# An encoder layer on one core: the opening's weight loads in groups, its preparation in pieces, pixels from two queues

### Which function is being tuned?

```python
h = concat([patches(x) @ W.T + b, txt], axis=1)              # 32 x 816 x 64
n = layernorm(h)
q, k, v = n @ Wq + bq, n @ Wk + bk, n @ Wv + bv
h = h + softmax(q @ k.T / 8) @ v
f = layernorm(h)
p = softmax(relu(f @ r_w1 + r_b1) @ r_w2 + r_b2)             # 6 experts
top_w, top_i = top_k(p, 2); share = softmax(top_w)
e = relu(relu(f @ e_w1 + e_b1) @ e_w2 + e_b2) @ e_w3 + e_b3  # every expert
h = h + sum(share * e[top_i])
```

### What does the change do?

All loads before were counted on `weights_loaded` and all preparation on `prep_filled` and `prep_copied`; now each group has a semaphore. The two weights that form the query product come first, with the first expert matrix; the other 17 loads go behind image 1. The twelve loads of `raw_b3` become two. Pixels of images 1 and 2 are halved between SyncE and ScalarE as those of image 0 were. ScalarE runs one small activation early (`warm`). The preparation stands as thirteen functions, five on TensorE and eight on VectorE, at places of their own in the second step. The bank tables of all steps and the orders of most are new as well: the same instructions in another order.

```diff
@@ sync @@
-            load_image(Step(0))
+            load_image(Step(0), range(1))
             sp.wait_ge(raw_zeroed, 1)
...
+            load_image(Step(0), range(1, BAND))
...
+            load_text(Step(0))
+            sp.wait_ge(consts_made, N_ZEROED)
+            load_first_weight(query_loaded, raw_first[0:D, QC:QC + D], Wq)
...
+            load_first_weight(first_loaded, raw_first[D:D + 1, EC:NF], e_b1.rearrange("(o e) h -> o (e h)", o=1))
...
-                for e in range(E_):
-                    row = (h * E_ + e) * TT
-                    load(raw_b3[row:row + TT, h * D:(h + 1) * D], e_b3[e:e + 1].broadcast_to([TT, D]))
...
+                    row = h * E_ * TT
+                    load(raw_b3[row:row + E_ * TT, h * D:(h + 1) * D], e_b3.unsqueeze(1).broadcast_to([E_, TT, D]))
 
             def body(S):
+                if 0 < S.at < RING:
+                    load_text(S)
                 if Step(S.at + 1).runs("X"):
-                    load_image(Step(S.at + 1))
-                if S.runs("X"):
+                    load_image(Step(S.at + 1), range(BAND))
+                if S.at == 0:
+                    load_weights()
+                if S.at >= RING and S.runs("X"):
                     load_text(S)
@@ tensor @@
             def fill_1(S):
-                prepare(S)
+                prepare_query(S)
+                prepare_first(S)
+                prepare_score(S)
+                prepare_expert(S)
                 patches_turned(S)
                 norm1_turned(S, 0)
                 norm1_turned(S, 1)
                 embed(S)
                 query(S)
+                prepare_bias(S)
@@ scalar @@
+            act.activation(warm[:, :], center[D:D + 1, 0:1], ACT.Copy)
...
+            def load_half(S):
+
+                b = S.image("X") + 1
+                rows = x[b, 0].rearrange("(t r p) (c w) -> r c t p w", t=TT, p=PATCH, w=2 * PATCH)
+                for i in range(BAND):
+                    for t in range(TT // 2, TT):
+                        act.dma_start(pixels[i * n:(i + 1) * n, b, t, :].rearrange("c (p w) -> c p w", p=PATCH),
+                                      rows[i, :, t]).then_inc(pixels_loaded[b], 16)
...
             def fill_0(S):
+                load_first(S)
                 patches_copy(S)
+                load_half(S)
 
             def fill_1(S):
+                load_half(S)
                 double1(S)
                 patches_copy(S)
                 high1(S, 0)
@@ vector @@
+            def prepare_router(S):
                 dve.wait_ge(weights_loaded, 16 * N_LOADS)
...
+            def prepare_spread(S):
+                dve.wait_ge(weights_loaded, 16 * N_LOADS)
...
             def fill_1(S):
-                prepare(S)
+                prepare_eyes(S)
                 total1(S)
+                prepare_turned(S)
+                prepare_first(S)
+                prepare_score(S)
                 variance1(S)
+                prepare_expert(S)
                 low1(S, 0)
+                add_bias(S)
                 low1(S, 1)
-                add_bias(S)
+                prepare_spread(S)
+                prepare_router(S)
+                prepare_bias(S)
```

One of the reordered pieces, the start of TensorE's steady step:

```diff
             def steady(S):
                 attend(S, "P", 3)
                 attend(S, "P", 4)
+                attend(S, "P", 5)
                 expert_out(S, "R", 4)
                 expert_out(S, "R", 5)
-                attend(S, "P", 5)
                 attend(S, "P", 6)
```

More of the change, by code:

```diff
@@ L58 @@
 STEADY_USES = (
[L59 to L63, removed]
+    ("A", ("scores", 0, 0), 3),
+    ("A", ("scores", 0, 1), 6),
+    ("B", ("scores_t", 0, 0), 1),
+    ("B", ("scores_t", 0, 1), 0),
+    ("A", ("scores", 1, 0), 5),
     ("A", ("scores", 1, 1), 2),
-    ("P", ("attn", 0), 0),
+    ("P", ("attn", 0), 7),
     ("P", ("attn", 1), 4),
-    ("T", ("router",), 7),
@@ L68 @@
[L68 to L71, removed]
-    ("A", ("scores", 2, 1), 0),
[L73 to L78, removed]
+    ("T", ("router",), 3),
+    ("X", ("patches",), 5),
+    ("B", ("scores_t", 1, 0), 6),
+    ("B", ("scores_t", 1, 1), 1),
+    ("A", ("scores", 2, 0), 4),
@@ L102 @@
-    ("X", ("embed",), 0),
[L103 to L112, removed]
+    ("A", ("scores", 4, 1), 7),
+    ("F", ("hidden2", 0), 0),
+    ("F", ("hidden2", 1), 6),
+    ("F", ("hidden2", 2), 4),
+    ("A", ("scores", 5, 0), 0),
+    ("A", ("scores", 5, 1), 2),
@@ new lines @@
+    ("B", ("scores_t", 3, 0), 7),
+    ("B", ("scores_t", 3, 1), 5),
+    ("B", ("scores_t", 4, 0), 1),
+    ("B", ("scores_t", 4, 1), 3),
+    ("F", ("hidden1", 4), 6),
+    ("F", ("hidden1", 5), 4),
+    ("A", ("scores", 6, 0), 0),
+    ("A", ("scores", 6, 1), 7),
+    ("B", ("scores_t", 5, 0), 2),
+    ("B", ("scores_t", 5, 1), 5),
+    ("E", ("norm1", 0), 1),
+    ("R", ("back",), 3),
+    ("E", ("norm1", 1), 6),
+    ("X", ("embed",), 0),
+    ("B", ("scores_t", 6, 0), 4),
+    ("B", ("scores_t", 6, 1), 2),
@@ L113 @@
+    ("T", ("hidden1", 0), 7),
+    ("T", ("hidden1", 1), 1),
+    ("E", ("query", 0), 5),
+    ("E", ("query", 1), 6),
+    ("F", ("hidden2", 3), 3),
+    ("F", ("moe",), 4),
+    ("F", ("hidden2", 4), 5),
+    ("B", ("blend",), 2),
     ("F", ("hidden2", 5), 0),
-    ("A", ("shift",), 1),
+    ("A", ("shift",), 6),
     ("P", ("norm2",), 3),
-    ("T", ("weights",), 6),
+    ("T", ("weights",), 7),
 )
@@ new lines @@
+        ("A", ("scores", 4, 1), 5),
+        ("A", ("scores", 5, 0), 2),
+        ("A", ("scores", 5, 1), 4),
+        ("A", ("scores", 6, 0), 0),
+        ("A", ("scores", 6, 1), 1),
+        ("X", ("embed",), 6),
+        ("E", ("norm1", 0), 7),
+        ("E", ("norm1", 1), 3),
+        ("A", ("shift",), 5),
+        ("E", ("query", 0), 2),
+        ("E", ("query", 1), 4),
+    ),
+    (
+        ("A", ("keys", 0), 5),
+        ("A", ("keys", 1), 6),
+        ("B", ("scores_t", 0, 0), 0),
+        ("B", ("scores_t", 0, 1), 1),
+        ("A", ("scores", 0, 0), 7),
+        ("A", ("scores", 0, 1), 2),
+        ("B", ("scores_t", 1, 0), 3),
+        ("B", ("scores_t", 1, 1), 4),
+        ("A", ("scores", 1, 0), 5),
+        ("A", ("scores", 1, 1), 6),
+        ("B", ("scores_t", 2, 0), 0),
+        ("B", ("scores_t", 2, 1), 7),
+        ("B", ("scores_t", 3, 0), 1),
+        ("B", ("scores_t", 3, 1), 2),
+        ("A", ("scores", 2, 0), 3),
+        ("A", ("scores", 2, 1), 5),
+        ("X", ("patches",), 4),
+        ("B", ("blend",), 0),
+        ("A", ("scores", 3, 0), 7),
+        ("A", ("scores", 3, 1), 6),
+        ("B", ("scores_t", 4, 0), 3),
+        ("B", ("scores_t", 4, 1), 4),
+        ("A", ("scores", 4, 0), 5),
+        ("A", ("scores", 4, 1), 1),
+        ("A", ("scores", 5, 0), 5),
+        ("A", ("scores", 5, 1), 7),
+        ("E", ("norm1", 0), 6),
+        ("E", ("norm1", 1), 3),
+        ("B", ("scores_t", 5, 0), 4),
+        ("B", ("scores_t", 5, 1), 5),
+        ("A", ("scores", 6, 0), 1),
+        ("A", ("scores", 6, 1), 2),
+        ("B", ("scores_t", 6, 0), 7),
+        ("B", ("scores_t", 6, 1), 6),
+        ("E", ("query", 0), 4),
+        ("E", ("query", 1), 3),
+        ("X", ("embed",), 5),
+        ("A", ("shift",), 1),
+    ),
@@ new lines @@
+    (
+        ("A", ("scores", 0, 0), 5),
+        ("A", ("scores", 0, 1), 3),
+        ("A", ("scores", 1, 0), 2),
+        ("A", ("scores", 1, 1), 1),
+        ("X", ("patches",), 3),
+        ("B", ("scores_t", 0, 0), 5),
+        ("B", ("scores_t", 0, 1), 6),
+        ("P", ("attn", 0), 2),
+        ("P", ("attn", 1), 4),
+        ("B", ("scores_t", 1, 0), 7),
+        ("B", ("scores_t", 1, 1), 1),
+        ("A", ("scores", 2, 0), 0),
+        ("A", ("scores", 2, 1), 5),
+        ("B", ("scores_t", 2, 0), 3),
+        ("B", ("scores_t", 2, 1), 2),
+        ("A", ("scores", 3, 0), 6),
+        ("A", ("scores", 3, 1), 4),
+        ("B", ("scores_t", 3, 0), 7),
+        ("B", ("scores_t", 3, 1), 0),
+        ("X", ("embed",), 1),
+        ("A", ("scores", 4, 0), 3),
+        ("A", ("scores", 4, 1), 2),
+        ("B", ("scores_t", 4, 0), 5),
+        ("B", ("scores_t", 4, 1), 7),
+        ("B", ("blend",), 0),
+        ("A", ("scores", 5, 0), 6),
+        ("A", ("scores", 5, 1), 4),
+        ("A", ("keys", 0), 3),
+        ("A", ("keys", 1), 5),
+        ("A", ("scores", 6, 0), 1),
+        ("A", ("scores", 6, 1), 7),
+        ("B", ("scores_t", 5, 0), 2),
+        ("B", ("scores_t", 5, 1), 6),
+        ("E", ("norm1", 0), 4),
+        ("E", ("norm1", 1), 3),
+        ("B", ("scores_t", 6, 0), 5),
+        ("B", ("scores_t", 6, 1), 2),
@@ L153 @@
         ("E", ("query", 0), 1),
         ("E", ("query", 1), 6),
-    ),
-    (
[L157 to L161, removed]
+        ("A", ("shift",), 7),
+        ("P", ("norm2",), 3),
+    ),
+    (
+        ("T", ("router",), 7),
+        ("A", ("scores", 0, 0), 5),
+        ("A", ("scores", 0, 1), 2),
+        ("T", ("logits",), 1),
         ("B", ("scores_t", 0, 0), 7),
@@ new lines @@
+        ("A", ("scores", 1, 1), 2),
+        ("B", ("scores_t", 1, 0), 3),
```

(320 more changed lines are left out.)

1258 lines of the change are left out of this document (443 added, 815 removed).

### What did one profiled run look like?

One profiled execution on the slowest core, in us unless ns is written; L12 is line 12 of the kernel. 1 busy time (PEld: TensorE's weight loads), 2 busy tenths in 40 slices (PEclk: granted clock), 3 DMA queues, 4 the chain that ended last, 5 costly groups with the idle time before them and its releaser, 6 DMA issues.

```text
span 949.9 us, 22891 instructions
## 1 busy us (share of the span) xinstructions
PE 899.2 (95%) x7322; PEld 583.3 (61%) x7322; DVE 743.5 (78%) x2085; ACT 517.0 (54%) x1217; POOL 414.6 (44%) x482
## 2 busy tenths in 40 slices
PE   1389999999999999999999999999999999999996
PEld 1276656666666666666666666666766666656542
DVE  0368778888888888888898888888988888788573
ACT  0046656565565655555666655655656556555431
POOL 2246644455444544555445444554444445433220
PEclk9999999999999999999999999999999999999999
DMA  2111033332233333332233333322333332202343
GB/s 29 17 17 17 7 64 62 71 71 59 43 60 73 73 63 71 72 69 44 50 72 73 66 69 71 69 51 42 71 73 71 65 71 67 55 22 63 76 108 78
DMA packets 159888, 56.11 MB, mean 59 GB/s; under 512 B 121627, under 2 KB 159772, under 8 KB 159772
## 3 DMA queue, kind: packets, MB, share of 16 engines
q1 hardware_dynamic: 157064, 54.37, 29.1%
q10 hardware_dynamic: 2708, 0.28, 0.2%
HBM read 47.27 MB, written 7.31 MB: 57 GB/s over the span
## 4 chain that ended last, share of the span: by engine, by line
PE 86%; DVE 3%; DMA 3%; SPq 2%; issue 2%; POOL 2%; ACT 1%; DVEq 0%; POOLq 0%; ACTq 0%
PE work L1176 15%; PE work L1150 15%; PE work L1192 14%; PE work L1210 7%; PE work L1137 7%; PE work L1161 6%; PE work L1290 3%; PE work L1308 3%; PE work L1202 2%; PE work L1219 2%; PE work L1268 2%; PE work L1247 2%; DMA spread<-share_rows 2%; PE work L1332 2%; PE work L1256 1%
## 5 line engine op out<-in xcount | busy, mean ns | idle before, releaser
L1807 ACT ACTIVATE probs<-work 128x408 f32<-128x408 f32 (+1 forms) x448 | 210.2, 511 | 117.1 <-PE work L1150 115.3
L2442 DVE TENSOR_REDUCE row_max<-work 128x1 f32<-128x408 f32 (+1 forms) x448 | 238.6, 572 | 13.0 <-PE work L1161 11.8
L1176 PE MATMUL work<-probs,keys 128*64 128x408 f32 x896 | 173.0, 509 | 0.0
L974 POOL TENSOR_TENSOR max_diag<-ident,minus_max 128x512 fp32r<-128x512 f32 (+2 forms) x96 | 60.0, 639 | 243.1 <-DVE minus_max L2453 243.0
L1192 PE MATMUL work<-act,w 128*64 128x408 f32 x768 | 153.3, 515 | 2.1 <-DVE scaled L2465 2.0
L1820 ACT ACTIVATE act<-work 128x408 f32<-128x408 f32 x192 | 97.5, 515 | 79.6 <-PE work L1192 62.0
L2465 DVE SCALAR_TENSOR_TENSOR scaled<-work,minus_b,spread 128x408 f32<-128x408 f32 x192 | 118.9, 635 | 10.3 <-DMA spread<-share_rows 6.1
L944 POOL TENSOR_TENSOR rstd<-var,minus_half 102x8 f32<-102x8 f32 x64 | 104.8, 1638 | 49.9 <-DVE var L2339 49.9
L1176 PEld LDWEIGHTS work<-probs,keys 128*64 128x64 f32 x896 | 61.2, 137 | 74.6 <-issue 73.0
L1161 PE MATMUL work<-x_hi,query_hi 64*128 64x408 f32 x448 | 95.8, 399 | 2.2 <-DVE row_max L2442 1.4
L2337 DVE TENSOR_REDUCE squares<-sq 102x8 f32<-102x512 f32 x64 | 43.3, 677 | 68.9 <-POOL sq L937 68.8
(11 more groups left out here) (154 smaller groups left out, 1614.1 us busy)
## 6 DMA issues: line engine op xcount, KB each, us to landing
spread<-share_rows SPq DMA_DIRECT2D x128, 306.0 KB, 5.5
pixels<-in_x SPq DMA_DIRECT2D x882, 7.0 KB
out<-result SPq DMA_DIRECT2D x32, 196.0 KB
share_rows<-exact_t SPq DMA_DIRECT2D x32, 19.1 KB, 1.4
h<-in_txt SPq DMA_DIRECT2D x32, 8.0 KB
out<-result SPq DMA_DIRECT2D x32, 8.0 KB
pixels<-in_x ACTq DMA_DIRECT2D x14, 7.0 KB
w<-in_L_ffn_expert_w SPq DMA_DIRECT2D x4, 48.0 KB
```

Source lines behind the costliest of these rows:

```text
L1176: mm = pe.matmul(bank[h * D:(h + 1) * D, 0:HALF], keys[:, S.ring1(stage), t, :], probs[:, S.prob(stage, t), h * HALF:(h + 1) * HALF], star ...
L1807: act.activation(probs[0:n, S.prob("B", t), h * HALF:(h + 1) * HALF], take_from(u)[0:n, 0:HALF], ACT.Exp, scale=SCALE).then_inc(drained[u. ...
L2442: dve.tensor_reduce(row_max[0:n, t, h:h + 1], work[u.bank][0:n, 0:HALF], AX.X, ALU.max).then_inc(drained[u.bank], 1)
```

### How fast was the old version?

| what | value |
| --- | --- |
| device time, median of three | 954.35 us |
| device time of the profiled execution | 951.72 us |
| its span | 949.9 us |
| TensorE matmuls busy | 899.2 us (95%) |
| VectorE busy | 743.5 us (78%) |
| ScalarE busy | 517.0 us (54%) |
| GpSimd busy | 414.6 us (44%) |
| share of TensorE in the chain that ended last | 86% |

### What was predicted before the run?

The prediction took the kernel as bound by TensorE once full, with the gain in the opening: 15.5 us earlier dense work less about 1.5 lost is 14 net, 954.35 - 14 = 940.3 us, 8 times in 10 between 934.5 and 946.

### Faster or slower?

Run time went down by 1.8%.

The changed kernel takes 936.77 us (median of four runs, 936.52 to 937.69) against 954.22 us for the kernel before (four runs, 953.52 to 954.77): 17.45 us less, a ratio of 0.9821 with a 95% interval of 0.9806 to 0.9836. Its profiled execution took 936.52 us with a span of 934.7 us, a typical one. That of before (951.72 us, span 949.9 us) was 2.5 us quicker than its median and quicker than each of its four timed runs, so the two profiles show 15.2 us of difference where the timed runs show 17.45.

The account below looks back on a forecast made before the run.

Parts of the forecast that it names:

- Its mechanism: Opening: image 0's tokens stand at 19.5 us, total taken at 38.8 behind 39 weight loads and preparation; total moves 21 us earlier.
- dense work would start 15.5 us earlier: Opening: the first row maximum, start of dense work, moves from 54.0 to near 38.5 us.
- let 1.5 us go lost: Filling steps: later images are issued only some 11 us earlier, so about 1.5 us may go lost, 14 net.
- The last preparation in front of the first row maximum: VectorE, opening: some 6.5 us of preparation after late weights land near 31, then 0.7 of total, before the first row maximum.
- ScalarE was expected free at 25: Opening: ScalarE issues 28 pixel transfers in 12.1 us before doubling the normed tokens; first query near 30, not 50.
- The late weights were to land near 31: Opening: 17 weight loads issued by SyncE behind image 1 land near 31 us; VectorE's spread, router and bias preparation waits.
- The total of image 0 was forecast at 18: Opening: after the change the total needs only its embedding and 0.8 us of eyes: about 18 us, 21 earlier.
- the first total needs only its embedding: Opening: image 0's total was said to need only its embedding and 0.8 us of eyes; text tokens were not named.
- The strongest other way: 25 steady steps: new bank numbers and orders cost TensorE 0.7 us each, 17.5 in all, about 958 us; chance of slower 0.03.

### Why was the prediction right, and where it was off?

**The main cause of the 17.45 us is the opening.** The norm of image 0 no longer stands behind all weight loads and the whole preparation, and its text comes early, so that the first row maximum starts at 36.24 instead of 53.99 us. With the new opening alone, all later bank tables and orders as before, the kernel took 941.4 us beside 954.89 (ratio 0.9854): 13.5 us. With the new tables and orders alone, on the old opening, the ratio was 1.0014. The remaining 3 to 4 us came only with both together.

**The forecast.** It gave 940.3 us, between 934.5 and 946; measured were 936.77. Its mechanism was that the first tokens of image 0 lay ready while VectorE waited for 39 weight loads (it put them all on SyncE; 12 are ScalarE's, but SyncE's came last) and then did all the preparation, and that dense work would start 15.5 us earlier when the norm no longer stood behind that. It started 17.75 us earlier: the first row maximum moved from 53.99 to 36.24 us. Of this the forecast let 1.5 us go lost on the way to the end. The two profiles lose about 2.5 us and are 15.2 us apart: the filling steps give back 3.3 us counted from the first score product, which moved by 18.4, the steady stretch 0.65, and the draining steps win 0.8. That the timed medians are 17.45 us apart, nearly the 17.75 of the first row maximum, comes from the profiled run of before, which was 2.5 us quicker than its median; what its slower runs did in those us is in no trace. So the mechanism was right, and the size of the gain was forecast within 3.5 us.

**The term that was mis-sized.** The last preparation in front of the first row maximum was put at 6.5 us. It takes 4.4 (from 31.25 to 35.64): copying the second bias, rounding the router's weights and adding the product to the third bias, while the centering of the first matrices is done by 21.9. The other terms came out close. ScalarE was expected free at 25 and was at 25.95, because its pixel issues take 0.52 us each there, 14.63 for 28, and not the 0.43 of SyncE's 12.12 before. The late weights were to land near 31 and to be waited for. They were there by 31.25, and VectorE did not idle for them: it came from the low part of the normed tokens, done at 31.2. So two paths, ScalarE's queue and the late weights, end at nearly the same time. The total of image 0 was forecast at 18 and came at 15.27; that was worth nothing, as ScalarE's queue held its tokens until 25.95.

**The step that was missing: the text.** The forecast said that the first total needs only its embedding. It also needs the 32 text tokens, and these were issued at 34.59 us in the kernel before, behind all weights and image 1's pixels. Had the change left them behind the pixels, most of the gain would not exist: with the text alone put back the kernel took 948.29 us, VectorE idle 16.4 us for it. The sum came out because the change moves the text too; the reason was incomplete, and that was luck.

**One gate or several.** With the total still early and the text early, but the preparation waiting for all weights at once as before, the kernel took 943.58 us. So the separate groups are worth 5 to 7 us of the 17.45. The parts can't be added up: each run moves the same chain, and it is the latest of its gates that counts.

**The two queues.** With the pixels of images 1 and 2 on SyncE alone the kernel took 946.65 us, 9.9 more. ScalarE's 28 issues do delay the doubled tokens by 2.7 us (23.2 to 25.95), but they spare SyncE as many issues in front of the late weights (6.2 us of the first row maximum) and of image 2's pixels (4.9 us of TensorE's wait). The Trainium skill, "DMA: Bandwidth & Descriptors", section "Issuing engines are not separate DMA queues", says that starting DMAs from several engines saves only the sequencer's time to initiate them, "which is usually small relative to the DMA itself". The trace agrees with the first half: the DMA share lies between 0.14 and 0.19 in the windows from 25 to 60 us, and what the second queue saves is issue time. It does not bear out the second: issuing one image's pixels takes 12.57 us, while with the text put back the small load issued at 29.97 us let its reader start at 31.70.

**The strongest other way** was that the new orders leave TensorE waiting 0.7 us in every steady step. They do not: the steady stretch of 24 images takes 648.55 against 647.90 us, under 0.03 us an image, and the orders alone gave 1.0014.

**What the 3 to 4 us of both together are** is settled in part, by the profiles of the five kernels in question:

| kernel | first score product at | to the first result store | to the 25th image's | to the end |
| --- | --- | --- | --- | --- |
| before | 53.24 | 113.92 | 647.90 | 134.84 |
| the change | 34.84 | 117.24 | 648.55 | 134.07 |
| new opening, old orders | 37.22 | 116.44 | 648.11 | 137.43 |
| old opening, new orders | 53.24 | 115.20 | 648.30 | 133.86 |
| the change with old steady and draining orders | 34.33 | 117.13 | 647.54 | 136.70 |

With the new opening and the old orders the first result store comes 1.6 us later than with the new ones. There TensorE waited 1.34 us for a PSUM bank that still held a product of the preparation; the new orders put the first scores into free banks. Another 3.4 us lie behind the twenty-fifth store, and the kernel with only the steady and draining orders of before loses 2.6 us there as well. In both TensorE waits about 2 us for VectorE's `scaled` (1.85 and 2.08 us), and the granted clock reads 0.50 for 3.4 us right behind it, worth up to 1.7. In the kernel before, with the same draining orders, that wait is 1.26 us and the clock stays at 1.00; with the new orders it is 0.88 us, and the clock stays too. So the larger part lies in the draining orders, by one profile of each kernel. The times of the last kernel, a ratio of 0.9853 with an interval from 0.9831 to 0.9875, are too wide to confirm it, and no run made this wait long or short by itself.

**Where the filling steps lose.** From the first score product to the first result store the profiles show 117.24 us after and 113.92 before. The forecast expected a loss because later images are issued earlier, and put it at 1.5 us without a working. In the profile after TensorE has no listed wait for pixels in this stretch. What differs is TensorE's pace, described below. Between these two points the kernel before runs at half pace for 12.9 us (53.24 to 62.7 and 66.1 to 69.5), the change for 20.5 (34.84 to 55.3). The 7.6 us more are worth up to 3.8, and 3.3 are lost. With the new opening and the old orders it is 19.2 us at half pace, 6.3 more than before, worth up to 3.2, and 2.5 are lost with the same orders. This is read from the traces; no run changed the pace by itself.

**What no run separates.** The change also splits the loads of the patch weights and their bias, and runs one small activation early. ScalarE's copy of the first patches starts at 11.27 instead of 16.08 us, and its 28 pixel issues start right behind it, so their end at 25.91 may rest on it. Nor was the joining of the twelve `raw_b3` loads (4.03 us of issue before) into two (1.68) taken back alone.

### What carries over to other kernels?

List, for the first instruction of the long chain, every tile that it reads and when each was issued: the early start pays only when the last of them moves too, and a small late transfer (here 8 KB of text) can hide behind a longer wait. A DMA queue's issue time is a resource of its own: count the issues in front of each load that anyone waits for, on both queues, and move what is late to where the queue is free. Look at which PSUM banks the setup holds: the new bank tables and orders helped here only behind the new opening. And price an earlier start of dense work at the pace that TensorE has then: here 7.6 us more of it ran at half pace, and most of what the filling steps gave back fits that.

### What did the runs show of the hardware?

TensorE's pace has two levels, and the distance of equal products shows which one holds. The products of these lines are two row tiles of 408 columns. Kernel after:

```profile
54.24 0.76 PE L1204 MATMUL work<-shifted_hi,x_hi 64*128 64x408 f32 x2
54.59 0.76 PE L1204 MATMUL work<-shifted_hi,x_lo 64*128 64x408 f32 x2
...
57.30 0.35 PE L1204 MATMUL work<-shifted_hi,x_hi 64*128 64x408 f32 x2
57.49 0.35 PE L1204 MATMUL work<-shifted_hi,x_lo 64*128 64x408 f32 x2
```

Kernel before:

```profile
64.46 0.38 PE L1137 MATMUL work<-x_hi,score_w_lo 64*128 64x408 f32 x2
64.65 0.39 PE L1137 MATMUL work<-x_lo,score_w_hi 64*128 64x408 f32 x2
...
67.91 0.57 PE L1150 MATMUL work<-shifted_hi,x_lo 64*128 64x408 f32 x2
68.25 0.57 PE L1150 MATMUL work<-shifted_lo,x_hi 64*128 64x408 f32 x2
...
69.76 0.37 PE L1150 MATMUL work<-shifted_hi,x_hi 64*128 64x408 f32 x2
69.95 0.37 PE L1150 MATMUL work<-shifted_hi,x_lo 64*128 64x408 f32 x2
```

The starts lie 0.34 us apart or 0.19, the two levels of 1.2 and 2.4 GHz. After the change the pace rises once, at 55.3 us; in the 10 us up to there TensorE was busy 9.65. In the kernel before it rises at 62.7, falls at 66.1 and rises again at 69.5. Before the fall TensorE had been busy 1.9 of the 3 us from 63 to 66, with one wait of 0.91. In the draining steps it fell right behind waits of 1.85 and 2.08 us in two kernels; later waits in the same kernels, of 2.21 us at 917.65 and 1.92 us at 914.48, and one of 1.98 us at 928.22 in the kernel before, had no fall behind them. So the length of the wait alone doesn't decide it.

The granted clock of a window needs care. With the pixels on one queue it reads 0.50 from 35 to 60 us, and for the changed kernel 1.00 from 25 to 60, while both run their products 0.34 us apart up to 54.9. The reason lies in the records: the trace of the changed kernel has none of the clock before 55.3 us, that of before none before 62.7, and a window without a record reads 1.00. From its first record on the clock agrees with the distance of equal products in the opening of every trace here; ahead of it only the distance tells.
